# Four passes of a two-layer network in one block of engine programs, with the opening work of a pass beside the one before

**Profile.** The page is one execution under the profiler, slowest core; times in us unless marked ns, Lnnn a source line. Parts: engine busy times, 40 slices in busy tenths (PEclk is TensorE's granted clock), DMA queues, the critical chain, the costliest instruction groups (busy, mean ns, idle before and its releaser), DMA issues. The chain is left out here.

```text
span 1828.7 us, 28220 instructions
## 1 busy us (share of the span) xinstructions
PE 1613.8 (88%) x10822; PEld 888.9 (49%) x10822; DVE 1314.2 (72%) x1832; ACT 948.5 (52%) x1354; POOL 618.1 (34%) x744
## 2 busy tenths in 40 slices
PE   4999948999999999975999999974899999999996
PEld 3888723334334333324788888861333433333332
DVE  6656467787777777715988888767777777777761
ACT  3555503666666666663444444420566566566564
POOL 1555501224224224241333333330132423423324
PEclk9999957999999999986999999986999999999998
DMA  3343285344534524013222221119442542533401
GB/s 107 128 140 117 99 154 74 84 59 88 102 46 94 106 37 105 2 42 122 86 70 70 70 68 61 59 41 139 87 69 36 127 73 42 134 61 53 89 2 47
DMA packets 118791, 145.89 MB, mean 80 GB/s; under 512 B 9728, under 2 KB 91776, under 8 KB 118400
## 3 DMA queue, kind: packets, MB, share of 16 engines
q1 hardware_dynamic: 118656, 144.09, 35.5%
HBM read 92.41 MB, written 50.86 MB: 78 GB/s over the span
## 5 line engine op out<-in xcount | busy, mean ns | idle before, releaser
L1117 DVE TENSOR_REDUCE a_max_in<-a_ps_ring 128x2 f32<-128x1024 f32 (+3 forms) x768 | 719.7, 951 | 222.5 <-PE a_ps_ring L1249 180.6
L1085 ACT ACTIVATE a_probs<-a_ps_ring 128x1024 f32<-128x1024 f32 (+3 forms) x768 | 609.1, 809 | 395.0 <-PE a_ps_ring L1227 393.1
L1227 PE MATMUL a_ps_ring<-a_q_stack,a_k_stack 99*128 99x512 bf16 (+3 forms) x1536 | 377.7, 329 | 40.3 <-DVE a_max_in L1117 29.2
L1245 PE MATMUL a_ps_ring<-a_k_stack,a_q_stack 96*128 96x512 bf16 (+3 forms) x1536 | 396.8, 343 | 5.0 <-DVE a_max_in L1117 3.9
L1004 POOL TENSOR_SCALAR_AFFINE_SELECT a_probs<-a_probs 128x512 f32<-128x512 f32 x256 | 162.6, 635 | 548.0 <-ACT a_probs L1085 547.9
L1266 PE MATMUL a_ps_pv<-a_probs,a_v 128*17 128x512 f32 (+3 forms) x3072 | 323.3, 492 | 12.6 <-POOL a_probs L1004 7.6
L697 PE MATMUL f_ps_up<-f_xT,f_up 128*128 128x512 f32 (+1 forms) x1152 | 290.1, 403 | 30.4 <-DVE f_hid L568 19.0
L1245 PEld LDWEIGHTS a_ps_ring<-a_k_stack,a_q_stack 96*128 96x128 bf16 x1536 | 116.5, 100 | 305.1 <-ACT a_probs L1085 144.8
L697 PEld LDWEIGHTS f_ps_up<-f_xT,f_up 128*128 128x128 f32 (+1 forms) x1152 | 213.5, 189 | 89.3 <-DVE f_hid L568 25.4
L422 POOL TENSOR_TENSOR f_hT<-f_hid,f_hT 128x512 fp32r<-128x512 f32 x112 | 163.8, 1480 | 220.8 <-ACT f_hT L478 220.8
L1227 PEld LDWEIGHTS a_ps_ring<-a_q_stack,a_k_stack 99*128 99x128 bf16 x1536 | 103.6, 97 | 173.5 <-DVE a_max_in L1117 126.0
(11 more groups left out here) (98 smaller groups left out, 1246.4 us busy)
## 6 DMA issues: line engine op xcount, KB each, us to landing
qk_parts<-f_parts SPq DMA_DIRECT2D x32, 768.0 KB, 5.9
a_q_stack<-qk_parts SPq DMA_DIRECT2D x192, 128.0 KB, 6.6
a_k_stack<-qk_parts SPq DMA_DIRECT2D x192, 128.0 KB, 7.1
values<-f_v_out SPq DMA_DIRECT2D x16, 544.0 KB, 4.3
a_v<-values SPq DMA_DIRECT2D x8, 1088.0 KB, 11.3
gate<-f_g_out SPq DMA_DIRECT2D x16, 512.0 KB, 3.0
a_g_in<-gate SPq DMA_DIRECT2D x32, 256.0 KB, 3.2
f_x_in<-in_x SPq DMA_DIRECT2D x8, 512.0 KB, 4.5
```

Source lines behind the costliest of these rows:

```text
L1085: nc.scalar.activation(probs[:, at:at + 2, 0:w], ps_ring[:, scores_ring(no), :, 0:w], ACT.Exp).then_inc(exp_done, 1)
L1117: nc.vector.tensor_reduce(max_in[:, gn % 2, piece, 2 * p:2 * p + 2, i], ps_ring[:, max_ring(no), :, 0:w], AX.X, ALU.max).then_inc(max_take ...
L1227: ins = nc.tensor.matmul(ps_ring[:, scores_ring(no), e, 0:w], k_stack[0:PRODUCTS + MAXROWS, head, j * P:(j + 1) * P], q_stack[0:PRODUCTS + ...
L1245: ins = nc.tensor.matmul(out[:, e, 0:w], q_stack[0:PRODUCTS, head, i * P:(i + 1) * P], k_stack[0:PRODUCTS, head, piece * BANK:piece * BANK ...
```

**Starting point.**

| what | before |
|---|---|
| time, median of 3 runs | 1830.07 us (1827.43 to 1830.12) |
| profiled execution, its own time | 1830.38 us |
| its span | 1828.7 us |
| PE busy | 1613.8 us (88%) |
| DVE busy | 1314.2 us (72%) |
| ACT busy | 948.5 us (52%) |
| POOL busy | 618.1 us (34%) |
| mean granted clock of TensorE | 0.951 |

**Reference program.**

```python
x = L0_attn_x                                   # (4, 1024, 256)
xn = _layernorm(x, axis=-1)
s = _L0_attn_ref(xn, wq, wk, wv, wo)            # ternary weights
g = _silu(_L0_ffn_ref(xn, w1, w2, w3))          # ternary weights, hidden 704
x = x + s * g
xn = _layernorm(x, axis=-1)
s = _L1_attn_ref(xn, W_attn, b_attn, W_proj, b_proj)
g = _silu(_L1_ffn_ref(xn, w_gate, w_up, w_down))  # hidden 1024, 2 of each 4 kept
x = x + s * g
```

**Change tried.** All four passes run in one block of engine programs, on tiles at fixed addresses that the passes share. In gate pass 0 and gate pass 1, PE and DVE make the 34 first tiles of maxima of the heads pass that follows (`EARLY`: which chunk of which block; those before block 8 use one bank pair of PSUM), and SyncE loads its first stacks; in heads pass 0, ACT and DVE split four of the seven weight pieces of gate pass 1 and make its first layer norm. The last projections of a heads pass are made inside the next gate pass. The rows of ones of the k stack, set by one DVE instruction before, are loaded by a DMA with each stack. The separate first block that loaded constants is gone.

```diff
+EARLY = ([(k, n) for k in range(3, 7) for n in range(5)] + [(7, 0), (7, 1), (7, 2), (7, 3), (7, 7), (7, 8)] + [(8, 0)] * 8,
+         [(7, n) for n in range(2, 11)] + [(8, 0)] * 9 + [(8, 1)] * 16)
+FIRST_TURN = ((7, 6), (8, 1))
...
     def max_ring(no):
-        return (2 * (no - AHEAD) + 1) % RING
+        return RING - 1 if no < NARROW else (2 * (no - AHEAD) + 1) % RING
...
+        sp.dma_start(k_stack[g][PRODUCTS:PRODUCTS + MAXROWS], ones_dram).then_inc(stack_loaded[g], 16)
...
-        nc.vector.memset(k_stack[PRODUCTS:PRODUCTS + MAXROWS], 1.0).then_inc(dve_set, 1)
-        dve.wait_ge(dve_set, 4)
...
+    def early_vector(dve, k, n):
+        for no, at in enumerate(early):
+            if at == (k, n):
+                maximum(dve, no)
...
-        for no in range(AHEAD):
-            maximum(no)
...
+        if no == NARROW:
+            gate.banks_free(pe)
+        if no == SLOTS and layer == 0:
+            pe.wait_ge(maxT_ready, 1)
+        before = no - AHEAD - 1
+        if before >= 0:
+            pe.wait_ge(exp_done, before + 1)
+        else:
+            after(pe, max_taken, no if no < NARROW + RING else no - RING + 1)
...
+    HIGH_AT = {(1, 18): 0, (1, 22): 1, (3, 8): 2, (3, 12): 3}
+    LOW_AT = {(2, 4): 0, (2, 8): 1, (3, 10): 2, (3, 14): 3}
...
+        @block.vector
+        def _(dve):
...
+            gate_0.vector(dve, no_work, heads_0.early_vector)
...
+            heads_0.vector(dve, gate_1.start_vector,
+                           lambda engine, g, n: gate_1.early_vector(engine, g, n, heads_0))
+            gate_1.vector(dve, heads_0.late_vector, heads_1.early_vector)
+            heads_1.vector(dve, no_work, no_work)
+            heads_1.late_vector(dve)
+
+        @block.tensor
+        def _(pe):
+            pe.wait_ge(dve_set, 3)
+            gate_0.tensor(pe, None, no_work, heads_0.early_tensor)
+            heads_0.tensor(pe, lambda engine: gate_1.start_tensor(engine, heads_0))
+            gate_1.tensor(pe, heads_0, heads_0.late_tensor, heads_1.early_tensor)
+            heads_1.tensor(pe, no_work)
+            heads_1.late_tensor(pe)
```

More of the change, by code:

```diff
@@ L35 @@
 TILES = T // P
+BLOCKS = B * T // BANK
 HG = 4
@@ L246, in tensor, with group_end, load_early, load_late @@
             self.up.ready(pe, 3)
+def group_end(b, g):
+    return (b * GROUPS + g + 1) * SLOTS
 class SplitBegin:
+    HIGH_AT = {(1, 18): 0, (1, 22): 1, (3, 8): 2, (3, 12): 3}
+    LOW_AT = {(2, 4): 0, (2, 8): 1, (3, 10): 2, (3, 14): 3}
     def __init__(self):
         self.weights = None
[L255 to L259, removed]
-            self.weights.scalar(act, i)
-    def vector(self, dve, stage):
-        for i in ((), (), range(2), range(2, 4), range(4, 7))[stage]:
+    def load_early(self, sp, point, heads):
+        if point == 0:
+            self.weights.load(sp, 2)
+        elif point == 1:
+            sp.wait_ge(heads.exp_done, group_end(B - 1, 0))
+            self.weights.load(sp, 0)
+            self.weights.load(sp, 1)
+        elif point == 3:
+            sp.wait_ge(heads.exp_done, group_end(B - 1, 2))
+            self.weights.load(sp, 3)
+    def load_late(self, sp):
+        for i in range(4, 7):
+            self.weights.load(sp, i)
+    def scalar_early(self, act, g, n):
+        if (g, n) in self.HIGH_AT:
+            self.weights.scalar(act, self.HIGH_AT[g, n])
+    def scalar_late(self, act):
+        for i in range(4, 7):
+            self.weights.scalar(act, i)
+    def vector_early(self, dve, g, n, heads):
+        if (g, n) in self.LOW_AT:
+            dve.wait_ge(heads.exp_done, group_end(B - 1, 1))
+            self.weights.vector(dve, self.LOW_AT[g, n])
+    def vector_late(self, dve):
+        for i in range(4, 7):
             self.weights.vector(dve, i)
@@ new lines, in gate_pass @@
+    xn = place("xn", [P, BT, D], F32)
+    xT = [[place(f"xT_{i}_{odd}", [P, KI, BANK], F32R) for odd in range(2)] for i in range(2)]
+    act_gate = place("act_gate", [P, 2, BANK], F32)
+    hid = place("hid", [P, 2, NCH, BANK], F32)
+    hT = [place(f"hT{i}", [P, 2, NCH, BANK], F32R) for i in range(2)]
+    g_out = place("g_out", [P, BT, D], F32)
+    rest = place("rest", [P, 2, BANK], F32)
+    parts = place("parts", [P, KI, 2, 3, BANK], BF16)
+    v_out = place("v_out", [P, 2, BT, HEADS, VC], F32)
@@ L367, in first_half_ahead, with load_x, early_sync, sync @@
         return (k - 1, 1) if k else None
[L369 to L377, removed]
+    def load_x(sp, k, x_stored):
+        after(sp, xn_done, k)
+        for s in x_stored:
+            sp.wait_ge(s, (k + 1) * 16)
+        sp.dma_start(x_in[:], x_v[k]).then_inc(x_loaded, 16)
+    def early_sync(sp, point, heads):
+        if point in (0, 4):
+            load_x(sp, point // 4, heads.out_stored)
+        begin.load_early(sp, point, heads)
+    def sync(sp, heads_before, beside):
+        if not sparse:
+            load_x(sp, 0, [])
+            begin.load(sp)
+            load_x(sp, 1, [])
+        else:
+            for s in heads_before.out_stored:
+                sp.wait_ge(s, B * 32)
+            begin.load_late(sp)
+        x_stored = heads_before.out_stored if sparse else []
         def store_parts(k, c):
@@ L403, in sync, with inverse_deviation, early_gpsimd, gpsimd @@
             store_parts(k, 1)
+        beside(sp, BLOCKS)
         store_g(BLOCKS - 1)
[L405 to L417, removed]
+    def inverse_deviation(pool, k):
+        pool.wait_ge(stats_done, k * 5 + 5)
+        nc.gpsimd.tensor_tensor(rstd[:], var_eps[:], minus_half[:], ALU.pow).then_inc(rstd_done, 1)
+    def early_gpsimd(pool, g, n):
+        if (g, n) == (2, 18):
+            inverse_deviation(pool, 0)
+    def gpsimd(pool, heads_before, late, beside):
         def low_part(k, half, m):
@@ L436, in gpsimd @@
                     if half == 0 and k < BLOCKS - 1:
-                        inverse_deviation(k + 1)
+                        inverse_deviation(pool, k + 1)
+                    if half == 0 and k == 0:
+                        late(pool)
                     low_qk(k, half)
@@ L445, in gpsimd, with take_xT, early_scalar, start_scalar @@
                         low_qk(k, half)
+                beside(pool, k, half)
         for m in range(NCH):
             low_part(BLOCKS - 1, 1, m)
[L449 to L457, removed]
+    def take_xT(act, k):
+        for ki in range(KI):
+            act.wait_ge(turned, k * KI + ki + 1)
+            if ki == 0:
+                after(act, up_full, (k - 1) * 2 * NCH)
+                after(act, qk_full, (k - 1) * KI * 2)
+                after(act, v_full, (k - 1) * 2)
+            nc.scalar.activation(xT[0][k % 2][:, ki], ps_xT[:, ki], ACT.Copy).then_inc(xT_high, 1)
+    def early_scalar(act, g, n):
+        begin.scalar_early(act, g, n)
+    def start_scalar(act):
+        take_xT(act, 0)
+    def scalar(act, heads_before, late, beside):
         def chunk_gate(k, half, m):
@@ L543, in scalar @@
                         if split:
+                            if split == (0, 0):
+                                for s in heads_before.out_stored:
+                                    act.wait_ge(s, B * 32)
                             for earlier in range(NCH):
                                 high_part(*split, earlier)
+                if sparse and k == 0 and n == 0:
+                    late(act)
+                beside(act, k, n)
             if k:
@@ L553, in ffn_pass, with low_xT, early_vector, start_vector @@
     ln_bufs = (x_in, xn, bn, mv, var_eps, rstd)
[L555 to L560, removed]
+    def low_xT(dve, k):
+        for ki in range(KI):
+            dve.wait_ge(xT_high, k * KI + ki + 1)
+            nc.vector.tensor_tensor(xT[1][k % 2][:, ki], ps_xT[:, ki], xT[0][k % 2][:, ki].bitcast(F32),
+                                    ALU.subtract).then_inc(xT_ready, 1)
+    def early_vector(dve, g, n, heads):
+        begin.vector_early(dve, g, n, heads)
+        for section in range(4):
+            if (g, n) == (2, 16 + section):
+                layer_norm(nc, dve, 0, section, ln_sems, ln_bufs)
+    def start_vector(dve):
+        low_xT(dve, 0)
+    def vector(dve, late, beside):
         def hidden(k, half, m):
@@ L628, in out_gate @@
                                         sig[:, t], ALU.mult).then_inc(g_done, 1)
[L630 to L635, removed]
+        if not sparse:
+            begin.vector(dve, 0)
+            for section in range(4):
+                layer_norm(nc, dve, 0, section, ln_sems, ln_bufs)
+            begin.vector(dve, 1)
+            low_xT(dve, 0)
+            begin.vector(dve, 2)
         for k in range(BLOCKS):
-            for chunk in SEQ:
+            for n, chunk in enumerate(SEQ):
                 if chunk[0] == "qk":
@@ L654, in vector @@
                         layer_norm(nc, dve, k + 1, 3, ln_sems, ln_bufs)
-                    if k == 0 and half == 0 and m < 2:
+                    if not sparse and k == 0 and half == 0 and m < 2:
                         begin.vector(dve, 3 + m)
```

(189 more changed lines are left out.)

667 lines of the change are left out of this document (308 added, 359 removed).

**Predicted.** PE was taken to set the pace inside passes but to idle at the three joints. From 1830 us, 75 for idle, 30 for openings and 5 for the first block came off, 15 was charged: 1735 us, range 1705 to 1770.

**After the run.** The edit saved 2.7% of the run time.

The changed kernel takes 1777.14 us (median of 4 runs, 1773.8 to 1779.33) against 1828.75 us of the kernel before on the same chip: a ratio of 0.9726, 95% interval 0.9705 to 0.9746. That is 52 us less, where 95 us less was forecast and at least 60 us by the range's upper bound. The profiled execution has a span of 1775.9 us and a mean granted clock of 0.968.

A forecast was written before the change was run, and what follows sets the result against it.

The forecast's parts named there:

- the range's upper bound: Whole kernel: the slowest time in the predicted range of 1705 to 1770 us, so 1770 us.
- PE has idle at the joints: Between passes: PE idle of about 20 us at the first joint, 25 at the second, 30 at the third goes.
- The DVE instruction that sets the rows of ones holds the joints open: First and third joint: PE has nothing while DVE sets ones and stacks load; the change takes that instruction off the path.
- The openings: Start of each heads pass: 34 tiles of maxima, 32 us of DVE, move earlier; 10 us net first, 20 second.
- about 25 of the 34 tiles were taken to lie in the drain: Gate pass 1: about 25 early tiles fall into its drain; 20 us net was taken from the second opening.
- the lumps of the weights: Heads pass 0: split weights put lumps on DVE and ACT; charged 15 us together with the bank pair's waits.
- PE's waits at the one bank pair: Blocks 3 to 7: one bank pair makes PE wait for DVE; charged 15 us together with the weights' lumps.
- the sum before the charge: Forecast terms without the added 15 us: joint idle 75, openings 30, lost separate first block 5 us won.
- The strongest way to the other side: 35 narrow tiles, heads pass 0: PE waits and weight lumps cost 105 plus 20 against 110 us won; 1845 us, slower 0.03.

**Why the forecast had the side right and the size wrong.**

**The main cause of the gain.** The kernel became 52 us faster because loads and a first norm that stood alone at the joints now run beside a pass at work, and the passes run into each other. It did not become faster by making the tiles of maxima early. With no early tile in either gate pass, all else as in the change, the kernel took 1770.01 us, against 1777.14 us with them and some 1828 us before. With the four early weight pieces alone put back behind heads pass 0 it took 1791.36 us, so they carry 14 us. How the rest is shared among the stacks, the first norm and the late projections no run shows.

**The main cause of the shortfall.** The forecast was 1735 us; 42 us are missing, and 41 of them at the third joint, where the tiles of maxima were priced wrongly. The forecast gave that joint 50 us: 30 of idle and 20 net from the opening of heads pass 1. From the gate of block 5 of gate pass 1 to the first exponential of heads pass 1 the kernel before took 126.2 us and the changed one 116.8 us, so 9.3 us were won. With no early tile that stretch took 104.1 us. So the idle gave 22 us, and the early tiles, put down at 20 us won, lost 13. They shortened the opening by 17.5 us (37.3 to 19.8), but they lengthened the last block of gate pass 1 (44.6 to 69.5 us) by 25 and the drain, its last projections (22.3 to 27.6 us), by 5.

In that last block PE stood 15.1 us before the first early tile; the gate's matmuls behind the tile start only at 1142.5 us, after it. The stack that the tile reads was loaded behind the store of an older block's gate on SyncE's queue, which waited 33.1 us for ACT. With the nine tiles moved out of that block, and the load as late as before, the block took 44.5 us and the kernel 1761.51 us. With the load moved ahead of the store the wait fell by 10.4 us and the span by 9.8 us; the load could not go further forward, as its place in SBUF was still in use. But the late load is not the whole: even with the nine tiles moved out, the stretch from the gate of block 5 to the first exponential was 98.0 us, that is 28 us won of the 50.

**Step by step.**
- *PE has idle at the joints, about 20, 25 and 30 us, which goes.* Right in kind and roughly in size. At the second joint the time from the last exponential to the first gate activation fell by 33 us (39.9 to 7.0). At the third, 22 us went with no early tile. At the first, with no early tiles in gate pass 0, the kernel was ahead by 18 us in heads pass 0, 4 to 5 us of it from its start.
- *The DVE instruction that sets the rows of ones holds the joints open.* Wrong. Replaced by a DMA in the old kernel it gave a ratio of 1.0016. In the old kernel PE went on at 260.49 us, when that instruction had ended; without it PE went on at 260.75 us, when the stack had landed. Removing one of two things that end together won nothing. What was left to hold the joint was the stack's load, which the change issues earlier; no run moved that load alone.
- *The openings give 10 us net at the first joint, 20 us at the third.* Here the sum failed. In gate pass 0 the 26 early tiles cost 17 us and brought 20, so 3.3 us were left, and the time with and without them can't be told apart (ratios 0.9726 and 0.9739). In gate pass 1 about 25 of the 34 tiles were taken to lie in the drain, where they would cost little. Only nine do: 16 stand behind its last projection, alone as before (with the next tile 14.5 us of DVE in the 19.9 us up to the first exponential), and nine stand in the last block, which they stretched by 25 us. Nor is the drain free: with 18 tiles it took 33.7 us, with none 22.3 us.
- *15 us for the lumps of the weights and for PE's waits at the one bank pair.* The lumps cost 6.7 us, as measured with and without them. The waits of PE for DVE at the tiles made with one bank pair in gate pass 0 came to 7.8 us. But the price of the work in gate pass 0 was 23 us: 17 us for the tiles, these waits among them, and 6 us that probably go with stack loads holding up block stores, which no run shows by itself. That the charge still made up for what the first joint fell short by is luck: up to group 1 of heads pass 0, 21.7 us were won where 35 us stood in the sum before the charge.
- *The strongest way to the other side, 1845 us by 3 us of wait at each of the 35 tiles made with one bank pair.* It did not come: instead of 105 us these waits came to some 27 us, 15.1 of them at the single late load.

**What to carry to other kernels.**

Work moved from a joint into a pass that is bound by the same engine can come back as time there: here 26 tiles cost 17 us in the pass and saved 20 us behind it, and the gain came from the loads and waits at the joints. Before work is counted as hidden, look where in the program it stands: 16 of the 25 tiles that were counted into a drain stood behind it. Where a load is moved ahead, read the queue that issues it: whatever its program waits for in front delays the load. Here a store of an older block waited 33.1 us, and PE stood 15.1 us for the load behind it. Before a wait is priced, look at what else ends near the same time: the releaser that the trace names may hide a second one right behind it.

**What was not expected of the hardware.**

The granted clock was 0.50, the lower of its two levels, from 1130 to 1142 us, while PE stood idle in its wait of 15.1 us, and 0.74 in the 8 us behind. Twelve matmuls of the gate took 4.69 us there and 3.02 us later in the same block (start, length, engine, line):

```profile
1142.53 4.69 PE L797 MATMUL ps_ring<-f_xT,f_up 128*128 128x512 f32 x12
...
1156.36 3.02 PE L797 MATMUL ps_ring<-f_xT,f_up 128*128 128x512 f32 x12
```

That price did not grow with the length of the hole. With the load moved ahead of the store, the wait was 4.7 us, and the same twelve matmuls behind it took just as long:

```profile
1132.50 4.82 PE L800 MATMUL ps_ring<-f_xT,f_up 128*128 128x512 f32 x12
```

Behind a wait of 3.3 us in the same block of the changed kernel twelve such matmuls took 4.59 us. So each of these waits, long or short, was followed by twelve matmuls that took 1.6 to 1.8 us longer, and shortening the long wait brought back its length alone. At the end of gate pass 0, where early tiles and waits alternate, the clock was at 0.50 from 260 to 280 us as well, and the last projection took 7.55 us against 4.35 us for an equal one just before. So early tiles with waits between them did not keep the clock up.
